# One pool of seven PSUM banks, split loads and stacks, and new issue orders in a two-layer kernel on eight cores

## What was changed

- Steps of TensorE's list name their PSUM bank (`max:0,0@2`): all banks but the small one form one pool of seven, and each step waits for whoever used its bank last.
- The lag and bias rows (68 partitions) are each loaded by two transfers, of 64 rows and of 4.
- The first part of `front`, the writes of the query parts of layer 0 and their read-backs are issued by ScalarE, the rest still by SyncE.
- Layer 0's parts are read back by halves of the tokens: 24 read-backs of 64 KB, and the first half's scores wait for their own 12 alone. Each read-back is now a step of its own.
- The write of the first query part can be let go ahead of the keys' remainder (`qhead`).
- All five lists have new orders. In GpSimd's, `pads` now stands ahead of `klast:0`, and `ystart` behind `bias:13`. In TensorE's, the last expert products of layer 1 (`mm2:1,1,...`) come earlier among the attention steps. ScalarE's has 19 table loads in place of 20.

```diff
-RING_BANKS = (0, 1, 2, 3)
-O_BANK = 4
 SMALL_BANK = 5
-OUT_BANK = 6
-BC_BANK = 7
 ORDER = {
     "SP": """
-        x:0 x:1 front:0 front:1 rows bias:0 rest part:0,0,1,0 part:0,0,1,1 part:0,0,0,0 part:0,0,0,1 part:0,0,1,2
-        stk:0,0,1,0 stk:0,0,1,1 part:0,0,0,2 stk:0,0,0,0 stk:0,0,1,2 stk:0,0,0,1 bcw stk:0,0,0,2 bcl:0 bcl:1 bcl:2
+        x:0 x:1 front:1 rows bias:0 rest part:0,0,1,0 part:0,0,1,1 stk:0,1,1,0,0 stk:0,1,1,0,1 stk:0,0,1,0,0
+        stk:0,0,1,0,1 stk:0,0,1,0,2 stk:0,1,1,0,2 part:0,0,1,2 stk:0,1,1,1,0 stk:0,1,1,1,1 bcw stk:0,0,1,1,0
+        stk:0,0,1,1,1 stk:0,0,1,2,0 stk:0,1,1,2,0 bcl:0 bcl:1 bcl:2 weights:0,0 weights:0,1 weights:0,2 weights:0,3
...
     "PE": """
-        bvec turnhh:0 turnhh:1 projv:0,0 kproj:0 projv:0,1 qproj:0 turnx:0 bc delta bias:5,0 bias:5,1 max:0,0 max:0,1
+        bvec turnhh:0@4 turnhh:1@0 projv:0,0 kproj:0@0 qproj:0 turnx:0 bc@4 projv:0,1 delta@0 bias:5,0@4 bias:5,1@1
...
-        pv:1,6 out:1,1,0 mm1:1,1,6 pv:1,7 out:1,1,1 mm1:1,1,7 out:1,1,2 mm2:1,1,24 mm2:1,1,25 mm2:1,1,26 out:1,1,3
-        mm2:1,1,27 mm2:1,1,28 mm2:1,1,29 flatT:1,1 mm2:1,1,30 mm2:1,1,31 attout:1,1
+        max:1,14@2 mm2:1,1,29 tp:11@6 flatT:1,0 tp:12@0 mm2:1,1,30 mm2:1,1,31 max:1,15@2 pv:1,5@6 out:1,1,0 tp:13@0
+        tp:14@2 out:1,1,1 tp:15@6 attout:1,0 pv:1,6@4 pv:1,7@0 out:1,1,2 out:1,1,3 flatT:1,1 attout:1,1
     """,
     "ACT": """
-        table:1 pads:0 pads:1 rates turnhh:0 turnhh:1 norm qk:0 kmid:0 turnx:0 qmid:0 bc delta bias:1 dA:0 dA:1 bias:3
+        front:0 table:1 pads:0 pads:1 rates turnhh:0 turnhh:1 norm qk:0 turnx:0 part:0,0,0,0 kmid:0 qmid:0 bc
+        part:0,0,0,1 stk:0,1,0,0,0 stk:0,0,0,0,0 stk:0,0,0,0,1 stk:0,0,0,0,2 part:0,0,0,2 stk:0,1,0,1,0 bias:1
+        stk:0,0,0,1,0 stk:0,1,0,1,1 stk:0,0,0,1,1 bias:3 stk:0,0,0,2,0 delta stk:0,1,0,2,0 stk:0,1,0,0,1 stk:0,1,0,0,2
...
     "POOL": """
-        consts qzero norm bias:1 bias:11 klast:0 ystart bias:13 pads residual mparts:0,0,0 mparts:0,0,1 mparts:0,0,2
+        consts qzero norm bias:1 bias:11 pads klast:0 bias:13 ystart residual mparts:0,0,0 mparts:0,0,1 mparts:0,0,2
...
+def banks():
+    return {s: int(word.split("@")[1]) for s, word in zip(steps("PE"), ORDER["PE"].split()) if "@" in word}
...
         for s in steps("PE"):
             if s[0] in SMALL_STEPS:
                 small_of[s] = len(small_of) + 1
+            if s in bank_of:
+                taken = range(bank_of[s], bank_of[s] + (2 if s[0] in ("kproj", "qk", "max", "unit", "tp") else 1))
+                bank_before[s] = {users[b] for b in taken if b in users}
+                users.update({b: s for b in taken})
...
+        def stack_in(engine, issue, l, a, qk, part, i):
+            if l == 0:
+                engine.wait_ge(*((zeroed, 1) if qk else (queries_zero, 1)))
+            else:
+                engine.wait_ge(s2_ps[0], len(units[0]))
+                if not qk:
+                    engine.wait_ge(queries_clear, 1)
+            engine.wait_ge(part_written[qk][part], 16 * (l * (a + 1) + 1))
+            row = (Q_PARTS, K_PARTS)[qk][part][i]
+            if l == 0:
+                dst = (queries0, keys0)[qk][:, :, half(a)]
+            else:
+                dst = keys1[:, :, 1 - a, :] if qk else queries1[:, :, tile(a)]
+            issue(dst[row:P:ROWS], part_scr(l, a, qk, part).rearrange("(r t) c -> r t c", t=PAIRS))\
+                .then_inc((stacked0, stacked1)[l][a], 16)
...
-                        sync.dma_start(pb, d["pos_biasT"].partition_broadcast(NO)).then_inc(off_loaded, 16)
-                        sync.dma_start(lag_i, d["lags"][0:LBW].partition_broadcast(NO)).then_inc(off_loaded, 16)
+                        for r in (slice(0, NO - NO % 16), slice(NO - NO % 16, NO)):
+                            n = r.stop - r.start
+                            sync.dma_start(pb[r], d["pos_biasT"].partition_broadcast(n)).then_inc(off_loaded, 16)
+                            sync.dma_start(lag_i[r], d["lags"][0:LBW].partition_broadcast(n)).then_inc(off_loaded, 16)
...
                 def max_scores(l, f):
-                    stack_wait(pe, l, a)
+                    for h in range(0 if l == 0 else a, a + 1):
+                        stack_wait(pe, l, h)
```

More of the change, by code:

```diff
@@ new lines @@
+        stk:0,0,1,0,1 stk:0,0,1,0,2 stk:0,1,1,0,2 part:0,0,1,2 stk:0,1,1,1,0 stk:0,1,1,1,1 bcw stk:0,0,1,1,0
+        stk:0,0,1,1,1 stk:0,0,1,2,0 stk:0,1,1,2,0 bcl:0 bcl:1 bcl:2 weights:0,0 weights:0,1 weights:0,2 weights:0,3
+        weights:0,4 weights:0,5 weights:0,6 bias:6 weights:0,7 bcl:3 bcl:4 bcl:5 bias:7,0 bias:7,1 bias:7,2 bias:7,3
+        bcl:6 bcl:7 bcl:8 bcl:9 bcl:10 bcl:11 bcl:12 bcl:13 bcl:14 bcl:15 weights:1,0 weights:1,1 weights:1,2
+        weights:1,3 weights:1,4 weights:1,5 part:1,0,1,0 part:1,0,0,0 part:1,0,0,1 part:1,0,0,2 part:1,0,1,1
@@ new lines @@
+        part:1,0,1,2 weights:1,6 stk:1,0,1,0,0 stk:1,0,1,0,1 stk:1,0,0,2,0 stk:1,0,1,0,2 stk:1,0,0,1,0 weights:1,7
+        stk:1,0,1,1,0 stk:1,0,0,0,0 stk:1,0,1,2,0 stk:1,0,0,1,1 stk:1,0,1,1,1 stk:1,0,0,0,1 stk:1,0,0,0,2 part:1,1,1,0
+        part:1,1,0,0 part:1,1,0,1 part:1,1,1,1 part:1,1,0,2 stk:1,1,1,0,0 stk:1,1,1,0,1 stk:1,1,1,0,2 stk:1,1,0,2,0
+        part:1,1,1,2 stk:1,1,0,1,0 stk:1,1,0,0,0 stk:1,1,1,1,0 stk:1,1,1,1,1 stk:1,1,0,0,1 stk:1,1,0,1,1 stk:1,1,0,0,2
+        stk:1,1,1,2,0 store:0 store:1
@@ L57 @@
[L57 to L61, removed]
@@ new lines @@
+        max:0,0@2 max:0,1@6 max:0,2@0 max:0,3@2 max:0,4@6 turn:0,0,0 max:0,5@0 max:0,6@2 turn:0,0,1 unit:0,0@6
+        unit:0,1@0 turn:0,0,2 max:0,7@2 pv:0,0@4 unit:0,2@0 max:0,8@6 out:0,0,0 unit:0,3@2 unit:0,4@0 unit:0,5@2
+        pv:0,1@4 max:0,9@0 pv:0,2@2 turn:0,0,3 max:0,10@6 max:0,11@2 out:0,0,1 unit:0,6@0 unit:0,7@6 out:0,0,2
+        max:0,12@0 max:0,13@2 pv:0,3@4 max:0,14@6 max:0,15@0 turn:0,1,0 max:0,16@2 max:0,17@6 out:0,0,3 unit:0,8@0
+        flatT:0,0 unit:0,9@2 max:0,18@0 turn:0,1,1 max:0,19@6 unit:0,10@2 unit:0,11@0 attout:0,0 pv:0,4@4 unit:0,12@2
@@ new lines @@
+        max:0,20@0 unit:0,13@6 turn:0,1,2 unit:0,14@2 pv:0,5 max:0,21@0 max:0,22@6 turnh:0 pv:0,6@4 unit:0,15@2
+        route:0,0 unit:0,16@0 max:0,23@6 unit:0,17@2 unit:0,18@0 pv:0,7 pv:0,8@2 unit:0,19@0 mm1:0,0,0@4 mm1:0,0,1@3
+        turn:0,1,3 mm1:0,0,2@0 mm1:0,0,3@1 pv:0,9 mm1:0,0,4@6 mm1:0,0,5@4 mm1:0,0,6@7 out:0,1,0 mm2:0,0,0@3
+        mm1:0,0,7@0 mm2:0,0,1 out:0,1,1 mm2:0,0,2 mm2:0,0,3 out:0,1,2 mm2:0,0,4@4 unit:0,20@0 unit:0,21@6 mm1:0,0,8@2
+        wT:0 mm2:0,0,5 mm2:0,0,6 unit:0,22@0 mm2:0,0,7 unit:0,23@6 b2:0 mm1:0,0,9@0 mm1:0,0,10@1 mm1:0,0,11@6
@@ L91 @@
[L91 to L95, removed]
@@ L106 @@
[L106 removed]
+        front:0 table:1 pads:0 pads:1 rates turnhh:0 turnhh:1 norm qk:0 turnx:0 part:0,0,0,0 kmid:0 qmid:0 bc
+        part:0,0,0,1 stk:0,1,0,0,0 stk:0,0,0,0,0 stk:0,0,0,0,1 stk:0,0,0,0,2 part:0,0,0,2 stk:0,1,0,1,0 bias:1
+        stk:0,0,0,1,0 stk:0,1,0,1,1 stk:0,0,0,1,1 bias:3 stk:0,0,0,2,0 delta stk:0,1,0,2,0 stk:0,1,0,0,1 stk:0,1,0,0,2
+        dA:0 dA:1 dA:2 dA:3 turn:0,0,0 turn:0,0,1 unit:0,0 unit:0,1 turn:0,0,2 osb:0,0,0 dA:4 unit:0,2 unit:0,3
@@ new lines @@
+        unit:0,4 dA:5 unit:0,5 osb:0,0,1 dA:6 osb:0,0,2 turn:0,0,3 unit:0,6 unit:0,7 osb:0,0,3 turn:0,1,0 unit:0,8
+        flatT:0,0 unit:0,9 turn:0,1,1 unit:0,10 unit:0,11 unit:0,12 unit:0,13 turn:0,1,2 attnorm:0 osb:0,1,0 unit:0,14
+        turnh:0 dA:7 unit:0,15 unit:0,16 unit:0,17 unit:0,18 rexp:0,0 osb:0,1,1 unit:0,19 dA:8 table:2 mm1:0,0,0
+        turn:0,1,3 mm1:0,0,1 mm1:0,0,2 mm1:0,0,3 mm1:0,0,4 mm1:0,0,5 mm1:0,0,6 osb:0,1,2 mm1:0,0,7 table:0 dA:9
+        unit:0,20 unit:0,21 wT:0 unit:0,22 unit:0,23 table:2 mm1:0,0,8 mm1:0,0,9 mm1:0,0,10 mm1:0,0,11 mm1:0,0,12
@@ L114 @@
+        attout:0,1 stC:9 stC:10 stC:11 stC:12 stC:13 stC:14 stC:15 norm1:0 q2:1,0 klast:1,0 norm1:1 q2:1,1 klast:1,1
     """,
     "DVE": """
-        zeros norm:0,0 norm:0,1 norm:1 bvec hh:0 hh:1 rates norm:2 projv:0,0 projv:0,1 kres:0 qk:0 bias:12 q2:0 dt
-        bias:2 bias:4 bias:5,0 bias:5,1 max:0,0 max:0,1 max:0,2 max:0,3 stB:0 max:0,4 max:0,5 stB:1 max:0,6 max:0,7
-        stB:2 scan:0 scan:1 stC:0 stC:1 max:0,8 max:0,9 max:0,10 max:0,11 out:0,0,0 scan:2 out:0,0,1 max:0,12 stC:2
-        max:0,13 out:0,0,2 max:0,14 max:0,15 max:0,16 out:0,0,3 max:0,17 max:0,18 attout:0,0 max:0,19 max:0,20
@@ L130 @@
-        attout:1,0 upd:1,0 tp:15 out:1,1,0 out:1,1,1 out:1,1,2 out:1,1,3 add:1,1,6 flatT:1,1 add:1,1,7 attout:1,1
-        upd:1,1
+        zeros bvec norm:0,0 norm:0,1 norm:1 hh:0 hh:1 rates norm:2 projv:0,0 qhead:0 kres:0 qk:0 bias:12 q2:0
+        projv:0,1 bias:2 bias:4 dt bias:5,0 bias:5,1 max:0,0 max:0,1 max:0,2 max:0,3 max:0,4 max:0,5 max:0,6 stB:0
+        stB:1 scan:0 max:0,7 scan:1 stB:2 stC:0 scan:2 max:0,8 out:0,0,0 stC:1 stC:2 max:0,9 max:0,10 out:0,0,1
+        max:0,11 out:0,0,2 max:0,12 max:0,13 max:0,14 max:0,15 out:0,0,3 max:0,16 max:0,17 max:0,18 max:0,19
@@ new lines @@
```

(62 more changed lines are left out.)

299 lines of the change are left out of this document (128 added, 171 removed).

## The program it belongs to

```python
# layer 0, s: a state-space scan over 16 states
xp = xn @ Wx.T;  Bm, Cm = xp[..., :16], xp[..., 16:32];  delta = softplus(xp[..., 32:])
h = exp(dt * A) * h + dt * bt * xt          # for every time step, 16 x 128 states
s = (einsum('bnh,bn->bh', h, ct) + D * xt) @ Wout.T
# layer 0, g: a causal attention block with 16 heads of 8, then 8 experts (gelu, top 2)
h = ln(xn) ; q, k, v = h@Wq+bq, h@Wk+bk, h@Wv+bv
a = softmax(causal(q k^T / sqrt(8))) v @ Wo + bo + h_in
w = softmax(top-2 of (ln(a) @ Wr + br))
g = sum_e w_e * (gelu(ln(a) @ w1_e + b1_e) @ w2_e + b2_e) + a
# layer 1, s: attention over 68 lags (0..64, 96, 128, 192) with a bias for each lag and head, then a gate
scores = q . k[n - lag] / sqrt(8) + pos_bias[lag, head]
s = (softmax(scores) v * sigmoid(xn @ Wgate.T + bgate)) @ Wout.T + bout
# layer 1, g: 8 experts without biases (gelu, top 2)
```

## Where the time went without the edit

| what | value |
|---|---|
| time, median of 3 runs | 224.41 us (224.03 to 224.65) |
| profiled execution: its own time | 225.43 us |
| its span, slowest core (core 4) | 223.7 us; cores 213.8 to 223.7 us |
| TensorE matmuls, busy | 180.7 us (81%) |
| VectorE, busy | 155.3 us (69%) |
| ScalarE, busy | 143.2 us (64%) |
| GpSimd, busy | 58.8 us (26%) |
| ScalarE table loads | 20, 25.7 us |

### Its profile

How to read it: one execution, slowest core, us unless ns; L and a number is a source line. 1 busy time by engine, 2 the same in 40 slices (tenths; PEclk the granted TensorE clock), 3 DMA queues, 4 the chain that set the end, 5 groups by cost and what they waited for, 6 DMA issues and landing times.

```text
span 223.7 us, 4484 instructions; the slowest of 8 cores (213.8 to 223.7 us)
## 1 busy us (share of the span) xinstructions
PE 180.7 (81%) x1548; PEld 134.8 (60%) x1548; DVE 155.3 (69%) x395; ACT 143.2 (64%) x253; POOL 58.8 (26%) x86
## 2 busy tenths in 40 slices
PE   0472048696978899999499979969999999998994
PEld 0330012242434345898499868869999978776683
DVE  7454568679896719857495778747756666979854
ACT  3354230273728699999958988632447996779860
POOL 7219920205305046631332250321111000000000
PEclk9999555879999999999969999999999999999999
DMA  5831565989899973467669679617863320000000
GB/s 105 149 128 51 158 182 55 219 207 271 263 240 289 233 202 115 88 95 64 119 76 125 91 120 145 207 39 229 242 157 79 76 64 3 1 4 0 3 12 15
DMA packets 19750, 27.53 MB, mean 123 GB/s; under 512 B 4624, under 2 KB 8856, under 8 KB 19536
## 3 DMA queue, kind: packets, MB, share of 16 engines
q1 hardware_dynamic: 19728, 27.24, 54.5%
HBM read 25.62 MB, written 1.61 MB: 122 GB/s over the span
## 4 chain that ended last, share of the span: by engine, by line
PE 35%; DMA 27%; DVE 16%; issue 6%; ACT 6%; SPq 5%; POOL 3%; DVEq 0%; ACTq 0%; POOLq 0%
DMA bc_mem<-scr_bc 21%; PE ps L890 13%; DVE maxq L1406 6%; PE ps L865 5%; DMA bias_kT<-in_lags 5%; PE ps L777 4%; PE ps L861 3%; PE ps L800 3%; SPq L569 3%; ACT probs_all L1016 3%; DVE ssm L1482 3%; DVE ssm L1488 2%; PE ps L737 1%; PE ps L635 1%; POOL kpart L1197 1%
## 5 line engine op out<-in xcount | busy, mean ns | idle before, releaser
L890 PE MATMUL ps<-w2s,mid 128*128 128x128 f32 x384 | 51.5, 283 | 4.3 <-DVE acc L1549 4.3
L890 PEld LDWEIGHTS ps<-w2s,mid 128*128 128x128 f32 x384 | 48.0, 196 | 7.0 <-issue 4.1
L1241 POOL TENSOR_TENSOR ssm<-ssm 128x512 f32<-128x512 f32 x16 | 22.6, 1412 | 42.0 <-DVE ssm L1488 41.6
L861 PE MATMUL ps<-h2T,w1s 128*128 128x256 f32 x128 | 31.3, 387 | 0.4 <-ACT mid L1072 0.4
L1072 ACT ACTIVATE mid<-ps,rest 128x256 f32<-128x256 f32 x64 | 26.6, 477 | 7.3 <-PE ps L861 5.1
L1406 DVE TENSOR_REDUCE maxq<-ps 128x2 f32<-128x256 f32 (+3 forms) x32 | 24.7, 818 | 3.5 <-PE ps L730 3.4
L965 ACT ACT_TABLE_LOAD x20 | 25.7, 1283 | 1.1 <-PEq L1676 0.8
L861 PEld LDWEIGHTS ps<-h2T,w1s 128*128 128x128 f32 x128 | 23.0, 192 | 3.9 <-ACT mid L1072 0.6
L1475 DVE TENSOR_TENSOR bc_mem<-bc_mem,xnT 128x512 f32<-128x512 f32 x16 | 11.4, 715 | 17.5 <-DMA bc_mem<-scr_bc 17.4
L1016 ACT ACTIVATE probs_all<-ps 128x768 f32<-128x768 f32 (+1 forms) x24 | 20.2, 888 | 5.4 <-PE ps L765 5.2
L1482 DVE TENSOR_TENSOR_SCAN ssm<-ssm,bc_mem 128x512 f32<-128x512 f32 x16 | 21.7, 1376 | 0.2
(11 more groups left out here) (203 smaller groups left out, 264.6 us busy)
## 6 DMA issues: line engine op xcount, KB each, us to landing
bc_mem<-scr_bc SPq DMA_DIRECT2D x16, 512.0 KB, 8.6
w1s<-in_w SPq DMA_DIRECT2D x16, 256.0 KB, 4.9
w2s<-in_w SPq DMA_DIRECT2D x16, 256.0 KB, 6.3
bias_kT<-scr SPq DMA_DIRECT2D x4, 1024.0 KB, 15.5
stack_words<-scr_parts SPq DMA_DIRECT2D x12, 128.0 KB, 2.8
stack_words<-scr_parts SPq DMA_DIRECT2D x12, 64.0 KB, 2.3
rest<-in_rest SPq DMA_DIRECT2D x1, 472.0 KB
scr_parts<-kpart SPq DMA_DIRECT2D x3, 128.0 KB, 2.0
```

The costliest lines, as they stand in the source:

```text
L861: ins = nc.tensor.matmul(ps[:, bank, 0:HW], w1s[:, e, tile(n % FT)], h2T[:, half(a)], start=True, stop=True)
L890: ins = nc.tensor.matmul(ps[:, out_bank(l, a, e), tile(i)], mid[:, m + P * i:m + P * (i + 1)], w2s[:, e, ft, :], start=(ft == 0 and i == 0 ...
L1241: nc.gpsimd.tensor_tensor(y, y, h_buf[:, m % SB, :], ALU.add).then_inc(y_added, 1)
```

## Expected

The prediction took the late first score (34.17 us) and, from 48 us on, TensorE as the fullest engine to bound the kernel: 224.4 - 4.5 (start) - 2.5 (rest) = 217.4 us, predicted as 217.5, range 211.5 to 222.5.

## Measured

Faster: a run takes 5.6% less time than it did.

The kernel with the change takes 212.3 us (median; compared executions 211.27 to 212.52 us) against 224.22 us before (223.67 to 224.65) on the same chip. The ratio is 0.9439, with a 95% interval of 0.9393 to 0.9484: 12 us faster, where 6.9 us were forecast. In some executions of either kernel, and of every experiment, one half of the chip's cores shows a lower TensorE clock and a longer span; these are left out of all comparisons.

What follows compares the result with a forecast made beforehand.

Steps and rivals of the forecast that it cites:

- The first score at 29.5 us instead of 34.2: Start of the kernel: first score near 29.5 us, against 34.17 before, a sum of minus 4 to 5 us.
- the 9 to 12 expected: Start: lag rows by 9 to 12 us, against 15.5, as 64 rows divide evenly and front weights leave SyncE's queue.
- about the 3 forecast: Start: the last key part done about 3 us sooner, near 20 us, because GpSimd's bias step is freed earlier.
- the read-backs bind and would save 2 to 3 us more: Start: after the last key part only the first half's read-backs, issued by two engines, are waited for; saves 2 to 3 us.
- this cost, at 1 us: Start: 1 us subtracted for twice the read-back issues, some on ScalarE, with its bias exponentials between them.
- Nearly all of it should reach the end: From first score to end: all that follows hangs on the start, so nearly all of its gain arrives.
- The rest, from 18 us of idle TensorE: 2 to 3 us: After 48 us: banks, one table load fewer and expert products in attention's waits recover 2 to 3 us of TensorE's idle 18.
- matmul work is unchanged: Behind the start: the change leaves TensorE's matmul work as it was; no gain was counted for it.
- With one table load fewer: After 48 us: one table load fewer is among the things that together could recover 2 to 3 us.
- The other side, orders that stall for 5 to 6 us: Between 48 and 185 us: fixed orders stall TensorE, ScalarE or scan 5 to 6 us more, ending at 225.5; slower: 0.08.

## Looking back

### Why the prediction was right in direction and too small

The kernel went from 224.2 to 212.3 us, 12 us faster (ratio 0.9439, interval 0.9393 to 0.9484), where 217.5 us were forecast with a range of 211.5 to 222.5: inside the range, near its fast end. The table puts the change in part by part. It has the mean of the eight cores' spans, how far that is below the kernel before on the same chip, and two stretches of the profiled execution, cut at the last gelu of layer 0.

| kernel | mean of spans, us | step | below before, same chip | first score to last gelu | from there to the end |
|---|---|---|---|---|---|
| before | 218.3 | | | 111.5 | 73.7 |
| with the new start | 216.3 | -2.0 | 2.1 | 113.0 | 73.7 |
| and the seven banks | 214.7 | -1.6 | 3.0 | 111.8 | 72.9 |
| and layer 1's new order | 211.2 | -3.5 | 7.4 | 108.2 | 72.6 |
| and layer 0's new order (the change) | 207.4 | -3.8 | 11.4 | 107.4 | 69.6 |

(The row with layer 1's order rests on one execution. Taken the other way round, layer 0's order brings 2.1 us, to 212.6 with stretches of 109.8 and 72.0 us, and layer 1's order together with its use of the pool 5.2: the two orders together bring more than the sum of each alone.)

**The main cause is the new order of the steps: 7.3 of 10.9 us, or 8.4 of 11.4 by the same-chip column.** This holds with the seven banks in place. What the new orders would bring without them isn't shown, since on the old ring of four banks their engines would wait for one another in a circle.

How an order gains is seen best in layer 0. Before, while the scores ran, TensorE was busy 44.1, VectorE 37.6 and ScalarE 29.1 of 54.3 us; in the experts' stretch behind it TensorE was busy 55.6, ScalarE 52.0 and VectorE 48.8 of 56.4 us. With TensorE full and the two others nearly so, that stretch can shrink only if work of all three leaves it. The new lists let three scan steps, their exponentials, eight gelus and their products run while the scores run (VectorE 47.6, ScalarE 39.3 us, 52 more matmuls); that stretch grew by 4 us, and the one behind it shrank from 58.0 to 49.7 in the mean of the cores. (1.6 of these 8.3 us are waits for state loads on two cores before; the other six went from 56.3 to 49.7.) TensorE is 99% busy in the shorter stretch too: of the 29 matmuls fewer, 382 to 353, 19 are the wide first products of the experts, whose mean time is the same (384 and 382 ns), so what left is work, not idle time.

Each piece was taken out again by itself. With the three scan steps back behind the scores the kernel took 219.8 to 222.5 us (ratio 0.987, interval 0.9789 to 0.9952); with the first expert products back behind them 221.6 us in the one execution that can be compared; with only three state loads moved behind 4 MB of bias rows 226.9 to 229.3 us (1.0179, interval 1.006 to 1.0299), slower than the kernel before. These losses, 7, 10 and 14 us of the mean of spans, are each about as large as what the orders bring together, or larger: the pieces don't add up, they depend on each other. The late loads made VectorE wait up to 16.25 us at once, and every later step of its list with it. With the late products the experts' stretch took 60.5 us, no less than the 58.0 before: TensorE had 403 matmuls in it and was busy 59.7 us, at a mean granted clock of 0.96 instead of 1.00.

**"The first score at 29.5 us instead of 34.2": nearly right in number, not in path.** It came at 30.5 (mean of the cores, 33.9 before). The lag rows were used from 12.6 us on (10.9 to 13.4 on the eight cores), at the late end or just past the 9 to 12 expected, and the last key part was done 3.5 us sooner, about the 3 forecast; but half of that, 1.7 us, is luck, since the same GpSimd operation took 1.16 us instead of 2.86, which no sentence of the forecast has. The step that failed is that the read-backs bind and would save 2 to 3 us more. TensorE's list has two small bias products ahead of the first score. Before, they ended only 0.9 us ahead of it in the mean of the cores, and no faster read-back could have gained more than that. After the change seven of eight cores start the first score as these products end. They started 2.5 us sooner in the mean (28.1 us instead of 30.6), and this with the 0.9 makes up the 3.4 us. On the slowest core ScalarE holds this second chain: its exponential for the bias started at 23.02 us though its input was ready at 21.67, because ScalarE was issuing a write and a read-back; five of the eight cores show this. The forecast had named this cost, at 1 us, but not as part of a chain of its own. SyncE also put six read-backs (3.7 us) ahead of the last part's write, which went out at 22.19 us though its data were ready at 19.26; on these seven cores the first score did not wait for that.

The Trainium skill, "DMA: Bandwidth & Descriptors", Why a DMA increments its semaphore by 16 and not by 1, states that a transfer uses the largest number of engines up to 16 that divides the outer dimension of both its sides, which makes 4 for 68 rows and 16 for 64. The trace fits, 12.6 us against 15.5, but the loads ahead in the queue changed too, and no run here parts the two.

**"Nearly all of it should reach the end": wrong by a factor of two.** The new start alone brought the first score 3.7 us sooner and the end 2.0 us; with everything else changed and the start of before put back, the mean of spans was 209.0 against 207.2 us on the same chip, 1.8 us. With the new start alone VectorE waited 8.1 us for state loads instead of 6.4 (mean of the cores), and the stretch from the first score to the last gelu grew by 1.5 us. By the kernel's time the worth of the start is within the intervals (0.957 with the old start, 0.9493 with the new one on the same chip).

**"The rest, from 18 us of idle TensorE: 2 to 3 us": the step that failed by most.** It was 8.9 us: 1.6 from the banks, 7.3 from the orders. The reading behind it took "matmul work is unchanged" for unchanged busy time, and saw room only in the 13.4 and 4.5 us in which TensorE stood idle. For the idle time that was about right: behind the first score it fell from 15.1 to 12.1 us in the mean of the cores, 3.0 us (2.2 in a second profile of the change). But for the same 1,548 matmuls TensorE was busy 181.2 us before and 176.2 and 174.7 us in the two profiled executions of the change, a term that the forecast put at nothing. About half of the gain came out of this busy time. The Trainium skill says in "Perfetto Trace Analysis", Identifying the Most-Contended Engine, that matmul busy share is not a good measure of how close a kernel is to roofline, since matmuls are pipelined. This trace agrees: the same matmuls fill 181.2 us in one order and 176.2 in another. Why they fill less isn't settled. The mean granted clock during attention rose from 0.87 to 0.90 and 0.93, but no run parts that from matmuls that overlap more. Adding up every engine's busy time by stage would have shown the room: in the 54 us of attention VectorE stood idle for 17, ScalarE for 25 and TensorE for 10, ahead of a stretch in which all three were nearly full.

**"With one table load fewer": small at most.** The table loads left in the profile after are 19, at 24.4 us, against 20 at 25.7; the kernel without the early gelus has one pair fewer still and was 10 us slower in the mean of spans.

**"The other side, orders that stall for 5 to 6 us": it didn't happen, but it was near.** The kernel whose list moves three loads by four places lost 15 us. The forecast gave the stall a small chance without naming anything that rules it out, so this part was luck.

A smaller part is in the scatter between cores. Before, the slowest profiled core was 4.7 us above the mean of spans, after 2.7. Before, cores 4 and 5 waited 17.4 and 15.8 us for state loads and the others at most 5.8. How much of the kernel's time this makes isn't settled: averaged over the compared executions of a chip, the slowest core is 2.6 us above the mean with the change on one chip and 3.6 on another, and 15.2 us of such waits on one core came back in a kernel with layer 1's old orders.

What stays open is how layer 1's order gains its 3.5 us. In the table it appears ahead of layer 0's last gelu (111.8 to 108.2 us), where TensorE has no step of layer 1 but the two bias products, and VectorE waited 5.8 us for state loads instead of 11.5 in the mean of the cores; one execution doesn't show whether that is the order or scatter. The 3 us behind the last gelu (72.6 to 69.6) come only when both orders are in.

### What to carry to other kernels

Cut the span into stages and add up every engine's busy time in each: work that one stage is full of and the stage before has idle time for is what an order can win; that TensorE is 99% busy in a stage doesn't rule it out, if it has idle time one stage earlier. Then follow each early step back to its transfer and put that ahead of large ones in the issuing engine's queue, since one late load holds the whole list behind it. Where a step waits for two chains, ask how far the second lies behind the first: here 0.9 us, which is all that a faster first chain alone could give. And don't count a gain at the start as a gain at the end: here 3.7 us became 2.0.

### What the runs showed of the hardware that was not expected

- A load's place in the issuing queue is worth far more than its issue: three 512 KB loads behind four of 1,024 KB made VectorE wait 16.25 us at once and cost 15 us, while a read-back took SyncE about 0.6 us to issue (3.73 us for six).
- The same GpSimd operation on a key part (128x512) took 2.85 us on all eight cores before and 1.14 to 1.97 us after, in another place of the lists. No run shows why.
- Without the early expert products, a stretch in which TensorE stood half idle was followed by a lower clock. At 80 to 85 us TensorE was busy 2.83 us and the granted clock was 0.99; in the next 5 us it was 0.50, the 1.2 GHz level, and in those after it 0.83. With the early products in the gap TensorE was busy 5.00 us and the clock 1.00 in all three. "TensorE: Matmul & The Clock Gate" in the Trainium skill, What's actually happening, puts it as "the default state is throttled, and activity releases the throttle"; the trace agrees.
- Eight cores with the same program wait very unequally for the same loads, 17.4 us on one and at most 5.8 on six others. A difference of 1 or 2 us is seen in the mean of the eight spans (216.5 to 219.1 us over 15 executions before) sooner than in the slowest.
